# Experts sorted by token count: eight parts of 1024 down to 256 rows in place of eleven blocks of 512

**Profiler page.** One profiled execution on the slowest core, in us unless ns is written; L12 is line 12 of the kernel. 1 busy time (PEld: TensorE's weight loads), 2 busy tenths in 40 slices (PEclk: granted clock), 3 DMA queues, 4 the chain that ended last, 5 costly groups with the idle time before them and its releaser, 6 DMA issues.

```text
span 3874.1 us, 44871 instructions; the slowest of 8 cores (3833.6 to 3874.1 us)
## 1 busy us (share of the span) xinstructions
PE 3515.0 (91%) x17570; PEld 1640.2 (42%) x17570; DVE 795.9 (21%) x1402; ACT 679.1 (18%) x1117; POOL 496.4 (13%) x698
## 2 busy tenths in 40 slices
PE   3789889989999999999999989889989988998887
PEld 3344444434444444444444434344434443444333
DVE  4423333566000001111311111111111111111054
ACT  3232224534111100001200111111110111111001
POOL 0000000035000000000020011111101111221220
PEclk7799999999999999999999999999999999999999
DMA  6587764254444454444365598999999999998974
GB/s 131 131 163 143 161 163 79 54 137 131 82 77 76 76 141 76 76 76 71 72 151 105 108 173 154 185 173 167 173 179 168 172 184 172 171 185 168 171 226 138
DMA packets 142923, 526.89 MB, mean 136 GB/s; under 512 B 19392, under 2 KB 19392, under 8 KB 130496
## 3 DMA queue, kind: packets, MB, share of 16 engines
q0 software_dynamic: 98976, 362.39, 55.1%
q1 hardware_dynamic: 43744, 161.63, 13.2%
HBM read 789.83 MB, written 94.37 MB: 228 GB/s over the span
## 4 chain that ended last, share of the span: by engine, by line
PE 75%; DMA 16%; DVE 3%; issue 2%; ACT 2%; POOL 0%; SPq 0%; DVEq 0%; ACTq 0%; POOLq 0%
PE fb L553 29%; PE fb L489 11%; DMA yg<-yst 11%; PE fb L505 10%; PE fb L441 9%; PE fb L617 3%; PE fb L602 3%; PE fb L470 3%; DMA xs<-xt_tok 2%; DVE bst L639 1%; PE fb L513 1%; PE fb L397 1%; DMA dnb<-wdb 1%; PE fb L304 1%; PE fb L395 1%
## 5 line engine op out<-in xcount | busy, mean ns | idle before, releaser
L602 PE MATMUL fb<-dnb,hT 128*128 128x512 bf16 x1936 | 474.4, 403 | 89.3 <-DMA dnb<-wdb 50.0
L553 PE MATMUL fb<-xT,wrG 128*128 128x512 bf16 x1936 | 433.8, 384 | 18.7 <-ACT xT L1041 18.7
L553 PE MATMUL fb<-xT,gub 128*128 128x512 bf16 x1936 | 426.7, 380 | 5.2 <-ACT xT L1041 5.2
L505 PE MATMUL fb<-w2b,hf 128*128 128x512 bf16 x1792 | 387.4, 379 | 0.0
L602 PEld LDWEIGHTS fb<-dnb,hT 128*128 128x128 bf16 x1936 | 193.7, 103 | 333.3 <-issue 151.2
L553 PEld LDWEIGHTS fb<-xT,wrG 128*128 128x128 bf16 x1936 | 191.0, 99 | 255.5 <-issue 34.1
L553 PEld LDWEIGHTS fb<-xT,gub 128*128 128x128 bf16 x1936 | 189.7, 98 | 235.5 <-issue 8.7
L1037 ACT ACTIVATE t<-fb 128x512 f32<-128x512 f32 x165 | 98.6, 597 | 983.6 <-PE fb L553 871.6
L505 PEld LDWEIGHTS fb<-w2b,hf 128*128 128x128 bf16 x1792 | 175.4, 98 | 211.4
L441 PE MATMUL fb<-xt,wrG 128*128 128x512 bf16 x1056 | 261.3, 389 | 0.0
L489 PE MATMUL fb<-xt,w1b 128*128 128x512 bf16 x1152 | 250.1, 379 | 0.0
(11 more groups left out here) (205 smaller groups left out, 3082.8 us busy)
## 6 DMA issues: line engine op xcount, KB each, us to landing
yg<-yst SPq DMA_DIRECT2D x176, 256.0 KB
xs<-xt_tok SPq DMA_DIRECT2D x32, 1024.0 KB, 11.3
w2b<-w POOLq DMA_DIRECT2D x64, 512.0 KB, 5.1
dnb<-wda POOLq DMA_DIRECT2D x64, 512.0 KB, 12.6
wrG<-weg POOLq DMA_DIRECT2D x59, 512.0 KB
gub<-weu POOLq DMA_DIRECT2D x59, 512.0 KB
xg<-zero SPq DMA_DIRECT2D x44, 512.0 KB, 18.7
xg<-xg SPq DMA_DIRECT2D x44, 512.0 KB, 8.9
```

What stands on the lines that cost most here:

```text
L505: ins = t.matmul(fb[tile][:], hf[:, tile, 4 * kg + k, :], w2b[j % 3][:, k, :], start=first, stop=False, skip_group_check=True)
L553: ins = t.matmul(bank[:], gub[l % 6][:, k, :], rhs(k), start=(k == 0), stop=(k == NCH - 1), skip_group_check=True)
L602: ins = t.matmul(fb[g % 4][:], hT[:, c, tile * 128:(tile + 1) * 128], dnb[d % 2][:, c, :], start=(c == 0), stop=(c == NEH - 1), skip_group ...
```

**Starting point.**

- time, median of three runs: 3882.14 us (3875.27 to 4391.59)
- the profiled execution's own time: 3875.61 us
- span of its slowest core; all cores: 3874.1 us; 3833.6 to 3874.1 us
- mean granted TensorE clock, by core: 0.953 to 0.959
- TensorE busy: 3515.0 us, 91% of the span
- VectorE, ScalarE, GpSimd busy: 795.9, 679.1, 496.4 us
- moved by the DMA queues: 526.89 MB, mean 136 GB/s
- chain that ended last: PE 75%, DMA 16% (stores `yg<-yst` alone 11%)

**Computes.**

```python
# x: 8192 tokens of D=2048 in all (1024 per core); E=8 experts, TOP_K=2, DE=1408, DS=2816
shared = jax.nn.silu(x @ Ws_gate) * (x @ Ws_up) @ Ws_down
scores = jax.nn.softmax(x @ W_router, axis=-1)
topk_vals, topk_idx = jax.lax.top_k(scores, TOP_K)
onehot = jax.nn.one_hot(topk_idx, E, dtype=x.dtype)
combine = jnp.einsum('bsk,bske->bse', topk_vals, onehot).reshape(b * s, E)
xf = x.reshape(b * s, d)
h = jax.nn.silu(jnp.einsum('td,edh->eth', xf, We_gate)) * jnp.einsum('td,edh->eth', xf, We_up)
y_all = jnp.einsum('eth,ehd->etd', h, We_down)
routed = jnp.einsum('etd,te->td', y_all, combine)
x = _layernorm(x + routed.reshape(b, s, d) + shared, axis=-1)
```

**Modification.** The eight experts are ranked by the number of tokens that this core sends them. The expert of rank r gets a part of min(1024, 2048 // (r + 1)) rows in the list: 1024, 1024, 682, 512, 409, 341, 292 and 256 rows, 4540 in all. Since every core has 2048 rows, no expert can have more than its part. Each expert's weights are loaded once, all through an index computed from the rank. The parts are worked in four pairs, (3, 4), (2, 5), (1, 6), (0, 7). In a pair, the gate/up groups of the two experts alternate by column chunk (a part of over 512 rows has two groups on the same weights); then come the down groups of the smaller expert (four column blocks, 2 to 4 tiles each) and those of the larger one (4 to 8 tiles). There are 121 gate/up groups as before, now of 256 to 512 columns, and 152 down groups where there were 176. `xT` and `hT` hold a pair, and for that the shared expert's `hsh` is stored to DRAM while it is computed and loaded back as `hsr` during the last pair's down part. Two buffers, not three, take gathered rows. The transposes of the first pair's eight tiles stand in the last eight shared groups; those of the next pair stand one after each down group. At the end, two of the shared expert's weight loads stand between the gathers of `yg` rows.

```diff
-NBLK = E + 3
+CAP = [min(1024, 2048 // (r + 1)) for r in range(E)]
+TILES = [(c + 127) // 128 for c in CAP]
+ROW0 = [sum(CAP[:r]) for r in range(E)]
+NROW = sum(CAP)
+NCLEAR = (NROW + 127) // 128
+PAIRS = [(3, 4), (2, 5), (1, 6), (0, 7)]
...
 NSG = 2 * NSH
-NGU = NSG + NEH * NBLK
+
+
+def pair_groups():
+    out, w = [], NSH
+    for p, pair in enumerate(PAIRS):
+        for c in range(NEH):
+            col = 0
+            for r in pair:
+                cuts = 1 if CAP[r] <= 512 else 2
+                size = (CAP[r] + cuts - 1) // cuts
+                for i in range(cuts):
+                    out.append((p, col + i * size, min(size, CAP[r] - i * size), c, w))
+                col += CAP[r]
+                w += 1
+    return out
+
+
+GU = pair_groups()
+NGU = NSG + len(GU)
+GU_END = [NSG + sum(1 for g in GU if g[0] <= p) for p in range(len(PAIRS))]
+
+
+
+DN = []
+for _p, _pair in enumerate(PAIRS):
+    for _i, _r in enumerate(_pair[::-1]):
+        for _n in range(4):
+            for _t in range(TILES[_r]):
+                DN.append((_p, _r, (0 if _i else CAP[_pair[0]]) + 128 * _t, min(128, CAP[_r] - 128 * _t), _n, _t,
+                           8 * _p + 4 * _i + _n))
+NDN = len(DN)
+DN_LOAD_DONE = [sum(1 for g in DN if g[6] <= d) for d in range(8 * len(PAIRS))]
+DN_FIRST = [min(j for j, g in enumerate(DN) if g[0] == p) for p in range(len(PAIRS))] + [NDN]
+
+PT0 = [sum(TILES[r] for pair in PAIRS[:p] for r in pair) for p in range(len(PAIRS) + 1)]
+
+PROW = [ROW0[r] + 128 * t for pair in PAIRS for r in pair for t in range(TILES[r])]
 
...
-    xg_d = nc.dram_tensor("xg", [NBLK * 512, D // 2], F32, kind="Internal").ap()
-    yg_d = nc.dram_tensor("yg", [NBLK * 512, D], F32, kind="Internal").ap()
+    xg_d = nc.dram_tensor("xg", [NROW, D // 2], F32, kind="Internal").ap()
+    hs_d = nc.dram_tensor("hs", [128, NSH, TC], BF16, kind="Internal").ap()
+    yg_d = nc.dram_tensor("yg", [NROW, D], F32, kind="Internal").ap()
...
-    xT = at("xT", [128, NCH, 512], BF16, 98272)
-    xg = [at(f"xg{i}", [128, D], BF16, 114656 + 4096 * i) for i in range(3)]
+    xT = [at(f"xT{p}", [128, NCH, 128 * sum(TILES[r] for r in pair)], BF16, 98272) for p, pair in enumerate(PAIRS)]
+    dnb = [at(f"dnb{i}", [128, NEH, 512], BF16, 143328 + 11264 * i) for i in range(2)]
+    xg = [at(f"xg{i}", [128, D], BF16, 165856 + 4096 * i) for i in range(2)]
     xg32 = [x.bitcast(F32) for x in xg]
-    yst = [at(f"yst{i}", [128, 512], F32, 126944 + 2048 * i) for i in range(2)]
-    dnb = [at(f"dnb{i}", [128, NEH, 512], BF16, 131040 + 11264 * i) for i in range(2)]
-    hT = at("hT", [128, NEH, 512], BF16, 153568)
-    sdb = [at("sdb0", [128, NEH, 512], BF16, 98272), at("sdb1", [128, NEH, 512], BF16, 209888)] + dnb
-    cmb = [at(f"cmb{i}", [128, D], F32, o) for i, o in enumerate((114656, 122848, 18944, 153568))]
+    hT = [at(f"hT{p}", [128, NEH, sum(CAP[r] for r in pair)], BF16, 174048) for p, pair in enumerate(PAIRS)]
+    yst = [at(f"yst{i}", [128, 512], F32, 203008 + 2048 * i) for i in range(2)]
+    hsr = at("hsr", [128, NSH, TC], BF16, 98272)
+    sdb = [at(f"sdb{i}", [128, NEH, 512], BF16, o) for i, o in enumerate((18944, 209888))] + dnb
...
-                ins = t.matmul(bank[:], gub[l % 6][:, k, :], rhs(k), start=(k == 0), stop=(k == NCH - 1),
+                ins = t.matmul(bank[:, 0:n], gub[l % 6][:, k, :], rhs(k), start=(k == 0), stop=(k == NCH - 1),
...
+            if i >= NSG - PT0[1]:
+                for hh in range(2):
+                    tensor_flip_block(t, i - NSG + PT0[1], hh)
+        for p in range(len(PAIRS)):
             for hh in (s_bva, s_bvd):
-                t.wait_ge(hh, 4 * (b + 1))
-            for c in range(NEH):
-                tensor_gate_up(t, NSG + NEH * b + c, NSH + NEH * b + c, lambda k: xT[:, k, :])
-            t.wait_ge(s_gdv, NSG + NEH * (b + 1))
-            for n in range(4):
-                d = 4 * b + n
-                t.wait_ge(s_dw[d % 2], 48 * (d // 2 + 1))
-                for tile in range(4):
-                    j = 4 * n + tile
-                    g = 16 * b + j
-                    if g >= 4:
-                        t.wait_ge(s_ye[g % 2], (g - 4) // 2 + 1)
-                    for c in range(NEH):
-                        ins = t.matmul(fb[g % 4][:], hT[:, c, tile * 128:(tile + 1) * 128], dnb[d % 2][:, c, :],
-                                       start=(c == 0), stop=(c == NEH - 1), skip_group_check=True)
-                    ins.then_inc(s_dmm, 1)
-                    if j in FLIP_AFTER and b + 1 < NBLK:
-                        f = FLIP_AFTER.index(j)
-                        tensor_flip_block(t, 4 * (b + 1) + f // 2, f % 2)
+                t.wait_ge(hh, PT0[p + 1])
+            for i in range(GU_END[p - 1] if p else NSG, GU_END[p]):
+                _, col, n, c, w = GU[i - NSG]
+                tensor_gate_up(t, i, w, n, lambda k: xT[p][:, k, xcol(p, col):xcol(p, col) + n])
+            t.wait_ge(s_gdv, GU_END[p])
+            for g in range(DN_FIRST[p], DN_FIRST[p + 1]):
+                _, r, col, m, n, tile, d = DN[g]
+                if tile == 0:
+                    t.wait_ge(s_dw[d % 2], 48 * (d // 2 + 1))
+                if g >= 4:
+                    t.wait_ge(s_ye[g % 2], (g - 4) // 2 + 1)
+                for c in range(NEH):
+                    ins = t.matmul(fb[g % 4][0:m, :], hT[p][:, c, col:col + m], dnb[d % 2][:, c, :], start=(c == 0),
+                                   stop=(c == NEH - 1), skip_group_check=True)
+                ins.then_inc(s_dmm, 1)
+                f = g - DN_FIRST[p]
+                if p + 1 < len(PAIRS) and f < 2 * (PT0[p + 2] - PT0[p + 1]):
+                    tensor_flip_block(t, PT0[p + 1] + f // 2, f % 2)
+        t.wait_ge(s_hr, 32)
...
         def gather_rows(q):
-            s.dma_start(out=xg32[q % 3][:], in_=xg_d[q * 128:(q + 1) * 128, :]).then_inc(s_xg[q % 3], 16)
-
+            s.dma_start(out=xg32[q % 2][:], in_=xg_d[PROW[q]:PROW[q] + 128, :]).then_inc(s_xg[q % 2], 16)
+
+        def spill(m):
+            s.wait_ge(s_gdv, gu_done(m))
+            s.dma_start(out=hs_d[:, m, :], in_=hsh[:, m, :]).then_inc(s_hs, 16)
+
+        for m in range(18):
+            spill(m)
         s.wait_ge(s_sc, 256)
-        for q in range(3):
+        s.wait_ge(s_hs, 288)
+        for q in range(2):
             gather_rows(q)
-        s.wait_ge(s_bt, 2)
-        gather_rows(3)
-        for b in range(NBLK):
-            if b + 1 < NBLK:
-                for q in range(4 * b + 4, 4 * b + 7):
-                    s.wait_ge(s_bt, 2 * (q - 3) + 2)
+        for m in range(18, NSH):
+            if m < 21:
+                for q in (2 * m - 34, 2 * m - 33):
+                    s.wait_ge(s_bt, 2 * q - 2)
                     gather_rows(q)
-            for j in range(16):
-                g = 16 * b + j
-                n, tile = j // 4, j % 4
+            spill(m)
+        for p in range(len(PAIRS)):
+            if p + 1 < len(PAIRS):
+                for q in (PT0[p + 1], PT0[p + 1] + 1):
+                    s.wait_ge(s_bt, 2 * q - 2)
+                    gather_rows(q)
+            for g in range(DN_FIRST[p], DN_FIRST[p + 1]):
+                _, r, _, m, n, tile, _ = DN[g]
+                if p + 1 == len(PAIRS) and g == DN_FIRST[p]:
+                    s.wait_ge(s_gmm, 2 * NGU)
+                    s.wait_ge(s_hs, 16 * NSH)
+                    for i in range(2):
+                        s.dma_start(out=hsr[:, 11 * i:11 * i + 11, :], in_=hs_d[:, 11 * i:11 * i + 11, :]).then_inc(s_hr, 16)
                 s.wait_ge(s_ye[g % 2], g // 2 + 1)
-                row = b * 512 + tile * 128
-                s.dma_start(out=yg_d[row:row + 128, n * 512:(n + 1) * 512], in_=yst[g % 2][:]).then_inc(s_ys[g % 2], 16)
-                if j == 3 and b + 1 < NBLK:
-                    s.wait_ge(s_bt, 2 * (4 * b + 4) + 2)
-                    gather_rows(4 * b + 7)
+                row = ROW0[r] + 128 * tile
+                s.dma_start(out=yg_d[row:row + m, n * 512:(n + 1) * 512],
+                            in_=yst[g % 2][0:m, :]).then_inc(s_ys[g % 2], 16)
+                f = g - DN_FIRST[p]
+                q = PT0[p + 1] + f // 2 + 2
+                if p + 1 < len(PAIRS) and f % 2 and q < PT0[p + 2]:
+                    s.wait_ge(s_bt, 2 * q - 2)
+                    gather_rows(q)
...
+        def by_row(src, dst, index, done):
+            g.indirect_dma_start(dst, None, src, bass.IndirectOffsetOnAxis(ap=index, axis=0)).then_inc(done, 16)
...
+        g.wait_ge(s_rv, 65)
+        w = NSH
+        for p, pair in enumerate(PAIRS):
+            for c in range(NEH):
+                for r in pair:
+                    pair_free(w)
+                    for i, src in enumerate((weg_d, weu_d)):
+                        l = 2 * w + i
+                        by_row(src.rearrange("e c p d -> (e c p) d"), gub[l % 6][:].rearrange("p a b -> p (a b)"),
+                               ixg[:, r, c:c + 1], s_gw[l % 6])
+                    w += 1
```

(144 more changed lines are left out.)

122 lines of the change are left out of this document (36 added, 86 removed).

**Outcome.** Run time went down by 7.5%.

The kernel after takes 3588.11 us (median of five runs) against 3887.1 us of the kernel before, measured beside it (median of five). The ratio is 0.925, 95% interval 0.9231 to 0.9268, or some 291 us less. The profiled execution has a span of 3586.1 us on its slowest core, 288.0 us less than before.

The account below looks back on a forecast made before the run. It took TensorE and the DMA engines as both close to full in the expert stage. Gate/up's 168 us and down's 86 us made 254 us, bytes gave 308 us; it chose about 265 us saved: 3615 us, range 3540 to 3710 us.

Parts of the forecast that it names:

- the gate/up gain: Expert stage's gate/up: 3872 matmuls stay at 224 ns, 867 us in all; 19.4% fewer columns save 168 us.
- the rest by the group: Expert stage outside gate/up: 630 us of down work, transposes and waits, 3.6 us per group; 152 groups for 176 save 86 us.
- the prediction's warning: Paired down parts: eight column blocks run on two weight and two result buffers, so more falls into the slow, DMA-bound half; unsized.
- the larger estimate by bytes: Expert stage: about 64 MB fall away, 11 MB are added; 53 MB at 172 GB/s is 308 us, not taken in full.
- its sum of 254 us: Expert stage: 168 us from gate/up columns and 86 us from fewer down groups, together 254 us saved.
- the first pair's transposes: First four tiles' transposes move into the shared stage; waits for first gathers may take back the 10 us freed.
- The way to no gain: Expert stage: lost overlap moves 207 MB at 137 GB/s, some 1510 us; time stays about 3890 us; within 2% chance 0.04.

**Why the prediction was right.**

The main cause of the measured gain (3588.11 us against 3887.1 us, ratio 0.925, or some 291 us) is that the change cuts TensorE's columns and the DMA engines' bytes in the expert stage at the same time, where before each of the two nearly filled the stage: TensorE was busy for 1349 of 1496 us, at a mean DMA share of 0.93. In the kernel before, 413 columns in place of 512 in every gate/up group alone saved some 24 us, 8/11 of the expert weights' bytes alone 42 us, and both together 191 us (ratio 0.9507). In the kernel after, with 512 columns alone put back the time was 3741.27 us, some 150 us more; with 38 MB of unused loads alone put back it was 3735.16 us, 147 us more (in part, perhaps, because weight loads waited behind them).

Where the two limits meet shows in the stretches, as means over the eight cores of each profile:

| us | gate/up | down | end of the kernel |
|---|---|---|---|
| before | 863.5 | 628.1 | 195.2 |
| before, columns cut | 806.1 | 651.2 | 198.5 |
| before, bytes cut | 861.5 | 608.1 | 193.4 |
| before, both cut | 700.5 | 604.6 | 193.2 |
| after | 686.8 | 546.4 | 170.7 |

Fewer bytes alone leave gate/up as it was and take 20 us from the down part. Fewer columns alone take 57 us from it and give 23 us back in the down part. With both, gate/up is 163 us shorter.

- The forecast was 3615 us in a range of 3540 to 3710 us; 3588.11 us lies inside, 27 us below the likeliest value.
- It took the gate/up gain from TensorE's price of a matmul, 168 us of 867 us by 19.4% fewer columns. The gate/up stretches went from 861.9 to 690.1 us on the slowest cores, 172 us. The size was right, but the sum left out a condition: with the bytes unchanged, cutting the columns alone brought 24 us in all. One block's gate/up had already stood at DMA share 0.96; with fewer columns TensorE's waits for down weights grew from 69.0 to 133.0 us, it waited 38.3 us for gate/up weights, and its matmuls ran at a mean granted clock of 0.92 (1228.6 us busy, against 1186.5 us at 0.96 with the bytes cut too). The term held because the stage's bytes fell as well, from 256.39 to 198.35 MB, which left the last two pairs' gate/up stretches at shares of 0.70 and 0.67.
- It priced the rest by the group, 3.6 us for 152 in place of 176 groups: 86 us. The measured 91 us (634.6 to 543.6; 82 in the mean of the cores) are 3.58 us per group. That the price stayed is in part luck. With both cuts made in the kernel before, a group cost 3.43 us and TensorE waited 24.0 us for down weights; in the kernel after it waited 72.3 us, 17.13 us at worst. So the prediction's warning, that a larger part of a pair's down work falls into the slow half, fits these waits, which took back what the fewer bytes gave.
- It set the larger estimate by bytes, 308 us, beside its sum of 254 us, and forecast a saving of 265 us; no row gives those 11 us. The measured 291 us look like the 308, but that is a coincidence: putting the columns back at unchanged bytes cost some 150 us, which an estimate by bytes alone cannot hold, and fewer bytes alone saved 42 us.
- It expected nothing net from the first pair's transposes (10 us freed, and given back in a wait). The first gate/up group starts 7 us earlier on the slowest core, 4 us in the mean of cores whose starts lie 37 to 40 us apart; TensorE waits 5.58 us for the first gathered rows in the shared stage.
- The term that it left out is the end of the kernel, where two of the shared expert's weight loads now stand between the gathers of result rows. From the shared expert's down product to the last instruction it took 188.8 us and takes 170.6 us (195.2 and 170.7 in the mean of the cores). With the order of those loads alone put back as before, the kernel took 3612.78 us, 25 us more, and TensorE waited 30.22 us for the third column block's weights. Of the 37 us between the sum of 254 us and the measured 291 us, that is the larger part.
- The way to no gain, the stage's bytes moving at 137 GB/s, did not come about: indexed loads and pairs moved 161 GB/s over the stage, up to 193 GB/s in a stretch.

Working the parts in pairs was not tried apart from the rest. The kernel before with both cuts still took 106 us more in its profile than the kernel after; 60 of these lie in the down stretches, where it has 24 more groups, 17 in gate/up, 20 at the end and 9 ahead of the stage. At its 3.43 us per group 24 groups would be 82 us, more than the 60, so in the down part the pairing shows no gain. How much of the 17 us is the pairing stays open.

**What to carry to other kernels.**

Where the rows show two resources near full in the same stretch (TensorE without gaps and a DMA share above 0.9), a cut of one alone mostly turns into waiting for the other; price a change by what both need afterwards, and look for changes that cut both, as loading each weight once for all its rows does. An estimate by TensorE and one by bytes that both come near the measured time prove neither; put one of the two back and see. And read the diff to its end: an order of loads moved in passing was worth 25 us here.

**What the runs showed of the hardware.**

Narrower matmuls with a fresh weight load each kept nearly the price of their columns. The groups of the stage after, by shape (busy us, mean ns of one):

```profile
L595 PE MATMUL fb<-xT,wrG 128*128 128x512 bf16 x928 | 205.2, 379 | 1.7 <-ACT xT L1089 1.7
...
L595 PE MATMUL fb<-xT,gub 128*128 128x341 bf16 x560 | 84.4, 311 | 0.0
...
L595 PE MATMUL fb<-xT,gub 128*128 128x256 bf16 x192 | 22.3, 273 | 0.0
```

Busy time over count is 221, 151 and 116 ns for 512, 341 and 256 columns, though a weight load took 98 ns (189.8 us over 1936): down to 256 columns the load stays hidden. The Trainium skill, "TensorE: Matmul & The Clock Gate", section "Back-to-back issue gap", gives a gap of N/2.4 + 2.5 ns for an isolated matmul, which would be 216, 145 and 109 ns; the trace agrees to within 7 ns. The same section's lower figure for a sustained stream, 131 ns at 512 columns, is not what this stream shows, and the measurement decides.

Not expected was how little the down part gained from free DMA time: with 8/11 of the weights' bytes in the kernel before, one block's down stretch went from 58 to 55 us while the DMA share fell from 0.97 to 0.80. On that core TensorE's waits for down weights fell from 69.0 to 41.3 us over the stage, and its waits for the copies into the two result buffers rose from 8.2 to 38.5 us, so a second wait stood close behind the first. How far the landing time of single loads and the buffers' stores each hold it was not separated.
